# Layer 0 attention: keys projected in score order, values permuted by a matmul, exponentials stored with heads innermost

**Profiler page.** One profiled execution on the slowest core, in us unless ns is written; L12 is line 12 of the kernel. 1 busy time (PEld: TensorE's weight loads), 2 busy tenths in 40 slices (PEclk: granted clock), 3 DMA queues, 4 the chain that ended last, 5 costly groups with the idle time before them and its releaser, 6 DMA issues. The chain is left out here.

```text
span 823.8 us, 16196 instructions
## 1 busy us (share of the span) xinstructions
PE 691.5 (84%) x5215; PEld 536.4 (65%) x5215; DVE 565.8 (69%) x1179; ACT 508.5 (62%) x1161; POOL 326.8 (40%) x332
## 2 busy tenths in 40 slices
PE   4367667559999999995997999999999829999990
PEld 2245445437877888884785888888888616676760
DVE  7689899985688878767865467888878643333333
ACT  3677787627887888882554577777777504444440
POOL 3545566672203222201221343655665441323230
PEclk9856887857999999997998599999999959999996
DMA  4695444311577776504000002402110011111105
GB/s 121 147 222 129 85 93 103 60 21 44 141 149 150 149 149 128 136 1 138 3 1 0 10 5 85 148 13 70 45 48 19 15 39 35 41 43 43 42 22 153
DMA packets 121687, 62.63 MB, mean 76 GB/s; under 512 B 66051, under 2 KB 109958, under 8 KB 121489
## 3 DMA queue, kind: packets, MB, share of 16 engines
q1 hardware_dynamic: 117232, 56.44, 29.6%
q0 software_dynamic: 2272, 4.27, 1.4%
q10 hardware_dynamic: 2112, 1.05, 0.4%
HBM read 41.15 MB, written 19.99 MB: 74 GB/s over the span
## 5 line engine op out<-in xcount | busy, mean ns | idle before, releaser
L1017 DVE TENSOR_TENSOR b_in_lo<-b_inner,b_in_hi 128x512 fp32r<-128x512 f32 x128 | 97.2, 793 | 42.5 <-ACT b_in_hi L958 42.3
L970 ACT ACTIVATE b_inner<-b_up,b_b_now 128x512 f32<-128x512 f32 x128 | 87.7, 688 | 32.8 <-PE b_up L720 31.4
L608 POOL TENSOR_TENSOR a_prob<-a_expd,a_rtotal 128x1024 f32<-128x1024 f32 x32 | 75.7, 2366 | 52.8 <-DVE a_rtotal L522 52.8
L1785 ACT ACTIVATE f_expd<-f_s,f_negmax 128x128 f32<-128x128 f32 x256 | 90.4, 371 | 8.6 <-DVE f_negmax L1883 8.6
L2030 DVE TENSOR_TENSOR f_expd<-f_expd,f_t 128x512 f32<-128x512 f32 x39 | 26.8, 688 | 84.7 <-PE f_t L1739 84.7
L1609 PE MATMUL f_s<-kT,qT 64*128 64x128 f32 x512 | 78.4, 298 | 2.7 <-ACT f_expd L1785 2.7
L958 ACT ACTIVATE b_in_hi<-b_inner 128x512 fp32r<-128x512 f32 x128 | 79.9, 633 | 0.0
L1583 POOL DMA_INDIRECT expert_rows<-f_prob,f_val x39 | 38.3, 982 | 97.2 <-DVE f_prob L2037 97.2
L1609 PEld LDWEIGHTS f_s<-kT,qT 64*128 64x128 f32 x512 | 65.8, 199 | 13.4 <-issue 9.3
L519 DVE TENSOR_REDUCE a_total<-a_expd 128x64 f32<-128x1024 f32 x32 | 62.8, 1962 | 8.0 <-ACT a_expd L561 8.0
L1878 DVE COPY_PREDICATED_SCALAR f_s<-f_mask,f_fill 128x512 f32 x64 | 48.0, 750 | 27.1 <-issue 26.6
(11 more groups left out here) (251 smaller groups left out, 1795.5 us busy)
## 6 DMA issues: line engine op xcount, KB each, us to landing
b_gate_rows<-gate_rows SPq DMA_DIRECT2D x8, 1024.0 KB, 8.2
sorted_rows<-b_empty SPq DMA_DIRECT2D x11, 726.0 KB, 14.0
kn<-k_parts SPq DMA_DIRECT2D x16, 288.0 KB
qn<-q_parts SPq DMA_DIRECT2D x16, 288.0 KB
b_w<-in_W_dram SPq DMA_DIRECT2D x14, 256.0 KB, 7.6
f_val<-sorted_rows SPq DMA_DIRECT2D x39, 66.0 KB, 1.8
kT<-in_Wg_dram SPq DMA_DIRECT2D x1, 2048.0 KB, 8.1
qT<-in_Wu_dram SPq DMA_DIRECT2D x1, 2048.0 KB, 9.4
```

What stands on the lines that cost most here:

```text
L608: g.tensor_tensor(prob[:, b, :, half * HT:half * HT + HT], expd[:, b, half, :, :], rtotal[:, half, :].unsqueeze(1).broadcast_to([P, H, HT] ...
L970: a.activation(inner[:, k % 2, c, :], up_ps[:, c, :], ACT.Gelu, bias=b1_now[:, b, c:c + 1]).then_inc(innered, 1)
L1017: v.tensor_tensor(in_lo[:, k % 2, c, :], inner[:, k % 2, c, :], in_hi[:, k % 2, c, :].bitcast(F32), ALU.subtract).then_inc(in_lo_done, 1)
L1785: ins = a.activation(expd[:, q, j, :], s_ps[:, q % 2, j, :], ACT.Exp, bias=negmax[:, q, j:j + 1], accum_out=total[:, q, j:j + 1])
```

**Starting point.**

| what | value |
|---|---|
| median of 3 runs | 826.27 us (821.51 to 829.66) |
| the profiled execution: its own time, and its span | 825.56 us, 823.8 us |
| VectorE busy over the whole span | 565.8 us (69%) |
| ScalarE busy over the whole span | 508.5 us (62%) |
| GpSimd busy over the whole span | 326.8 us (40%) |
| stage of the first attention's loop | about 36 to 172 us |
| VectorE, ScalarE, GpSimd busy in 104 to 126 us | 20.91, 16.68, 13.78 of 22 us |
| share of the 16 DMA engines in 36 to 60 us, and in 104 to 126 us | 0.96, 0.44 |

**Reference program.**

```python
def _L0_xattn_ref(q, k, v, Wq, bq, Wk, bk, Wv, bv, Wo, bo):
    qh = (q @ Wq + bq).reshape(n, H, t, D)      # n=16, H=16, t=128, D=8
    kh = (k @ Wk + bk).reshape(n, H, t, D)      # a plain reshape, no transpose
    vh = (v @ Wv + bv).reshape(n, H, t, D)
    scores = jnp.einsum('nhtd,nhsd->nhts', qh, kh) / jnp.sqrt(jnp.float32(HID))
    attn = jax.nn.softmax(scores, axis=1)       # over the heads
    out = jnp.einsum('nhts,nhsd->nhtd', attn, vh).reshape(n, t, H * D)
    return out @ Wo + bo

x = x + _L0_xattn_ref(_layernorm(x), ctx, ctx, ...)
x = x + _L0_ffn_ref(_layernorm(x), ...)
x = x + _L1_xattn_ref(_layernorm(x), ctx, ctx, mask, ...)
x = x + _L1_ffn_ref(_layernorm(x), ...)
```

**Patch.** Keys are projected with the tokens of each batch in another order, so that the loaded kn is used by the score matmul directly, as columns with a step of 16; ScalarE's arrangement and the tile kh go away. The key places of a batch therefore stand in another order, and the values are brought into the same order: they are loaded as rows (val_rows), multiplied on TensorE by a 0/1 matrix `swap`, and copied by ScalarE from PSUM into val. The exponentials are stored with heads innermost. The keys of batch n+2 are now loaded when the scores of batch n are done, together with its queries, and the values of batch n ahead of the output shuffle of n-2. The projection's PSUM tile is single, its other bank holds the permuted values, and the residual add has moved forward in VectorE's body.

```diff
-                    t.matmul(k_ps[:, k % 2, :], wk[:], ctxT[:, k * GT:k * GT + GT],
+                    t.matmul(k_ps[:, k % 2, :], wk[:],
+                             ctxT[:, k * GT:k * GT + GT].rearrange("p (n h b) -> p n b h", h=H, b=RT),
                              start=True, stop=True).then_inc(k_mm, 1)
...
 def load_values(eng, keep, n, b):
     src = keep["v_dram"][bass.ds(n, 1)].rearrange("n (h b) (l d) -> (b l) (n h) d", b=RT, d=DH)
-    eng.dma_start(keep["val"][:, b, :, 0:DH], src).then_inc(keep["val_in"][b], 16)
+    eng.dma_start(keep["val_rows"][:, b, :, :], src).then_inc(keep["val_in"][b], 16)
...
-        expd = sb("a_expd", [P, 2, 2, H, HT])
+        expd = sb("a_expd", [P, 2, 2, HT, H])
...
-        y_ps = ctx.enter_context(nc.psum_tensor("a_y", [P, 2, GT], F32))
+        y_ps = ctx.enter_context(nc.psum_tensor("a_y", [P, GT], F32))
+        w_ps = ctx.enter_context(nc.psum_tensor("a_w", [P, GT], F32))
... SyncE
-                sp.wait_ge(keyed, 1)
-                load_keys(sp, keep, 2, 0)
                 def body(n, b):
-                    if isinstance(n, int) and n == 1:
+                    if isinstance(n, int) and n == 2:
                         sp.wait_ge(keep["kqv_out"][1], SENT)
-                    if not isinstance(n, int) or n + 3 < NB:
-                        sp.wait_ge(keyed, n + 2)
-                        load_keys(sp, keep, n + 3, 1 - b)
                     if not isinstance(n, int) or n + 2 < NB:
                         sp.wait_ge(scored, 2 * n + 2)
+                        load_keys(sp, keep, n + 2, b)
                         load_queries(sp, keep, n + 2, b)
                     if past(n, 2):
+                        sp.wait_ge(swapped, n - 1)
+                        load_values(sp, keep, n, b)
                         shuffle(n - 2, b)
-                        load_values(sp, keep, n, b)
... TensorE
                 def scores(n, b, half):
-                    t.wait_ge(keyed, n + 1)
+                    t.wait_ge(k_in[b], n * 8 + (16 - 8 * b))
                     t.wait_ge(q_in[b], n * 8 + (16 - 8 * b))
+                    keys = kn[:, b, :, :].rearrange("k l t -> k (l t)")
                     for h in range(H):
                         cols = slice(RT * h, RT * h + RT)
                         ins = t.matmul(s_ps[:, half, h, :],
-                                       kh[:, b, h, :, :],
+                                       keys[:, h:PIECES * T:H],
                                        qn[:, b, half * HJ:half * HJ + HJ, cols],
                                        start=(h % 8 == 0), stop=False, skip_group_check=True)
...
+                def swap_keys(n, b):
+                    t.wait_ge(val_in[b], n * 8 + (16 - 8 * b))
+                    if past(n, 1):
+                        t.wait_ge(valued, n)
+                    t.matmul(w_ps[:, 0:D], swap[:], val_rows[:, b, :, :], start=True, stop=True).then_inc(swapped, 1)
                 def body(n, b):
                     for half in range(2):
                         shift(n, half)
                         if past(n, 1):
                             mix(n - 1, 1 - b, half)
+                        if half == 1:
+                            swap_keys(n, b)
                         if not isinstance(n, int) or n + 1 < NB:
                             t.wait_ge(exped, 2 * n + half + 1)
                             scores(n + 1, 1 - b, half)
... VectorE
-                    v.tensor_reduce(total[:, half, :], expd[:, b, half, :, :].rearrange("p h t -> p t h"),
-                                    AX.X, ALU.add).then_inc(summed, 1)
+                    v.tensor_reduce(total[:, half, :], expd[:, b, half, :, :], AX.X, ALU.add).then_inc(summed, 1)
... ScalarE
-                    a.activation(expd[:, b, half, :, :], s_ps[:, half, :, :], ACT.Exp,
+                    a.activation(expd[:, b, half, :, :].rearrange("p t h -> p h t"), s_ps[:, half, :, :], ACT.Exp,
                                  scale=float(D) ** -0.5).then_inc(exped, 1)
...
-                def arrange_keys(n, b):
-                    a.wait_ge(k_in[b], n * 8 + (16 - 8 * b))
+                def copy_values(n, b):
+                    a.wait_ge(swapped, n + 1)
                     if past(n, 2):
-                        a.wait_ge(scored, 2 * n - 2)
-                    a.activation(kh[0:KS, b, :, :, :],
-                                 kn[:, b, :, :].rearrange("k l (h b) -> k h b l", b=RT),
-                                 ACT.Copy).then_inc(keyed, 1)
+                        a.wait_ge(mixed, 2 * n - 2)
+                    a.activation(val[:, b, :, 0:DH], w_ps[:, 0:D].rearrange("p (h d) -> p h d", d=DH),
+                                 ACT.Copy).then_inc(valued, 1)
...
                     exponentials(n, b, 1)
-                    if not isinstance(n, int) or n + 2 < NB:
-                        arrange_keys(n + 2, b)
+                    copy_values(n, b)
... GpSimd
-                    g.tensor_tensor(prob[:, b, :, half * HT:half * HT + HT], expd[:, b, half, :, :],
+                    g.tensor_tensor(prob[:, b, :, half * HT:half * HT + HT],
+                                    expd[:, b, half, :, :].rearrange("p t h -> p h t"),
                                     rtotal[:, half, :].unsqueeze(1).broadcast_to([P, H, HT]),
                                     ALU.mult).then_inc(probed, 1)
```

More of the change, by code:

```diff
@@ L278, in _ @@
                 v.memset(keep["qn"][:], 0.0).then_inc(rows_zero, 1)
-                v.memset(keep["kh"][:], 0.0).then_inc(rows_zero, 1)
+                v.memset(keep["kn"][:], 0.0).then_inc(rows_zero, 1)
                 v.memset(keep["val"][:], 0.0).then_inc(rows_zero, 1)
@@ L332, in load_keys @@
                      ap=[[PIECES * T, PARTS * DH], [D * T, PARTS], [1, PIECES * T]])
-    eng.dma_start(keep["kn"][:, b, :, :], rolled).then_inc(keep["k_in"][b], 16)
+    eng.dma_start(keep["kn"][0:KS, b, :, :], rolled).then_inc(keep["k_in"][b], 16)
 def attend_layer0(nc, io, keep):
@@ L349, in sem @@
             return nc.alloc_semaphore(n)
-        x, ident, kh, kn, qn, val = (keep[name] for name in ("x", "ident", "kh", "kn", "qn", "val"))
+        x, ident, kn, qn, val = (keep[name] for name in ("x", "ident", "kn", "qn", "val"))
+        val_rows, swap = keep["val_rows"], sb("a_swap", [P, P])
         k_in, q_in, val_in = keep["k_in"], keep["q_in"], keep["val_in"]
@@ L367, in attend_layer0 @@
         biased, identr_done = sem("a_biased"), sem("a_identr_done")
-        keyed = sem("a_keyed")
+        swap_zero, swap_done = sem("a_swap_zero"), sem("a_swap_done")
+        swapped, valued = sem("a_swapped"), sem("a_valued")
         scored, maxed, shifted, exped = sem("a_scored"), sem("a_maxed"), sem("a_shifted"), sem("a_exped")
@@ L464, in mix @@
                     if half == 0:
-                        t.wait_ge(val_in[b], n * 8 + (16 - 8 * b))
+                        t.wait_ge(valued, n + 1)
                         if past(n, 2):
@@ L476, in project @@
                     t.wait_ge(oT_in[b], n * 32 + (64 - 32 * b))
-                    if past(n, 2):
-                        t.wait_ge(x_done, n - 1)
-                    t.matmul(y_ps[:, b, 0:D], oT[:, b, :], wo[:], start=True, stop=True).then_inc(yed, 1)
+                    if past(n, 1):
+                        t.wait_ge(x_done, n)
+                    t.matmul(y_ps[:, 0:D], oT[:, b, :], wo[:], start=True, stop=True).then_inc(yed, 1)
+                def swap_keys(n, b):
+                    t.wait_ge(val_in[b], n * 8 + (16 - 8 * b))
+                    if past(n, 1):
+                        t.wait_ge(valued, n)
+                    t.matmul(w_ps[:, 0:D], swap[:], val_rows[:, b, :, :], start=True, stop=True).then_inc(swapped, 1)
                 scores(0, 0, 0)
                 scores(0, 0, 1)
+                t.wait_ge(swap_done, 1)
                 def body(n, b):
@@ L526, in residual @@
                     v.tensor_tensor(x[:, bass.ds(n, 1), :], x[:, bass.ds(n, 1), :],
-                                    y_ps[:, bass.ds(b, 1), 0:D], ALU.add).then_inc(x_done, 1)
+                                    y_ps[:, 0:D].unsqueeze(1), ALU.add).then_inc(x_done, 1)
                 def body(n, b):
                     maximum(n, 0)
+                    if past(n, 4):
+                        residual(n - 4, b)
                     if past(n, 1):
@@ L535, in body @@
                     totals(n, b, 0)
-                    if past(n, 4):
-                        residual(n - 4, b)
                 v.wait_ge(biased, 1)
@@ L570, in copy_out @@
                                  ACT.Copy).then_inc(ot_done, 1)
-                def arrange_keys(n, b):
-                    a.wait_ge(k_in[b], n * 8 + (16 - 8 * b))
+                def copy_values(n, b):
+                    a.wait_ge(swapped, n + 1)
                     if past(n, 2):
-                        a.wait_ge(scored, 2 * n - 2)
-                    a.activation(kh[0:KS, b, :, :, :],
```

(16 more changed lines are left out.)

**Effect.** The kernel now needs 1.8% more time.

The changed kernel took 841.26 us (median of 4 runs, 835.32 to 844.79), the kernel before 826.21 us beside it (821.51 to 829.66). The ratio is 1.018, with a 95% interval of 1.010 to 1.026: slower by about 15 us.

What follows compares the result with a forecast made beforehand. The prediction had VectorE bounding the first attention before, then took 7.1 us a batch: 8 us gained over 12 batches, 3 at the start, 1 in the tail, so 826.3 - 12 = 814 us, range 802 to 825.

Steps and rivals of the forecast that it cites:

- A batch at 7.1 us: First attention's loop: a batch falls from 7.80 to 7.1 us, 0.7 us gained in each of 12 batches, 8 us.
- VectorE's saving: First attention's loop: a total falls from 1.96 to about 1.2 us, so VectorE needs about 6.1 us a batch.
- GpSimd at half as much again: First attention's loop: GpSimd, reading exponentials with a step, goes from 4.7 to 7.1 us a batch, an estimate.
- The value load on a loop: First attention's loop: value load issue, landing, wait behind keys and queries, permutation and scores make some 7 us.
- TensorE's strided loads of the keys: First attention's loop: with GpSimd's product at 4 us, they lengthen it to 8 us or more a batch, 828 in all.
- A head start of 3 us: Start of the first attention: scores no longer wait for a 3.80 us arrangement; 3 us counted as gain.

**Why the prediction was wrong.**

The forecast was 814 us, a gain of 12; the change cost 15. The main cause: a batch of the first attention became a serial path through several engines that is longer than what VectorE needed before, 8.71 us against 7.66, and 16.2 us over the stage. The change made the instructions on that path longer (an exponential 1.91 instead of 1.02 us, a group of scores 1.16 to 1.21 instead of 0.64 to 1.03 us) and put new waits on it, while what it saved lay on engines that then idled. With the exponentials written contiguously (which leaves them in the wrong places, so that kernel shows a cost and is not usable), the residual add put back at the end and the permutation moved behind the scores, the stage took 116.7 instead of 135.0 us (118.8 before the change), and the kernel 818.08 us against 823.54 for the kernel before on the same chip.

- **A batch at 7.1 us: VectorE needs 6.1, GpSimd 7.1 and the value load's loop some 7, and the largest sets the time.** This was the step that failed. VectorE's saving came as forecast, 1.96 to 1.21 us a total, but a sum of one engine's work is only a lower bound, and the loop that the time hung on was not in the list. In the changed kernel's trace a shift, an exponential and a group of scores follow one another twice a batch, since each half's score bank is single, and with the projection that is 8.82 us. With heads innermost put alone into the kernel before, VectorE was relieved in the same way, and the kernel went from 821.29 to 842.67 us; ScalarE there had 8.2 us of work in a batch of 9.09, the arrangement and the longer exponentials among it.
- **The exponential was left at its old 1.02 us.** The prediction priced the step where GpSimd reads and not where ScalarE writes. Written contiguously again, and nothing else changed, it was back at 1.02 us and the stage was 7.4 us shorter; in the stage's first batch, which has no other loop beside it, 8.44 us became 6.68. The profile of before held the hint: the key arrangement, ScalarE's one operation with a large step in SBUF, took 3.80 us for 2048 numbers, 1.86 ns each, while the exponential took 1.02 us for 1024, 1.00 ns each. The Trainium skill says of SBUF (page "SBUF — State Buffer", section "Door 1: The DMA port swizzle") that consecutive accesses to one 16-byte line run at full rate and each new line costs. These runs agree for ScalarE's write with a step of 64 bytes (1.91 against 1.02 us) and VectorE's read with 256 (1.96 against 1.21 us).
- **GpSimd at half as much again, 7.1 us a batch.** It took 2.89 us for 2.37, 22% more, 5.8 us a batch: no bound as an engine, but a link of the second loop. The Trainium skill gives about 50% for reads with a step above 8 bytes, in kernels written for GpSimd's own cores (page "GPSIMD Engine Reference", section "Performance pitfalls for Q7 kernels"). This trace shows 22% for GpSimd's product of two inputs, one of them with a step of 64 bytes, and the measurement decides.
- **The value load on a loop, some 7 us.** The mechanism was right, and so were its terms, but they were added up wrongly: issues of 1.8, landing of 2.9 and 2 more behind the keys and queries, 1.3 for permutation and scores make 8.0 us, not 7. That is more than the 7.8 us of a batch before the change, so the prediction's own terms gave no gain in the loop. Where this loop was bare, with the write contiguous and the residual add at the end, it took 7.9 us once around and the stage 123.5 us; taking the permutation off it gave 6.8 us. In the changed kernel the other loops were longer, and TensorE's matmuls waited only 0.4 us in all for the value loads.
- **The residual add was not priced.** Moved forward, it makes VectorE wait about 3 us a batch for the projection ahead of the total that GpSimd needs. This closes the second loop (residual add, total, product, mix, permutation, scores, projection), 8.5 us where it was bare. Put back alone it gave 4.4 us of the stage but nothing clear in the whole (840.68 us), and with the contiguous write 4.1 us of the stage more than the write alone.
- **TensorE's strided loads of the keys were only named as a risk.** Taking neighbouring columns alone gave 8.9 us of the stage, the largest single gain, a part of it by a higher granted clock (0.76 for 0.61).
- **A head start of 3 us.** The first exponential came 2.2 us later, not earlier. The arrangement ahead of the scores is gone, but VectorE's first maximum then waited 7.4 us for GpSimd's bias add, which started at 39.0 us instead of 36.4, behind the building of the 0/1 matrix (0.7 us) and a later start of the stage. The first keys' store was issued 1.3 us later (24.08 against 22.78 us): the key projection, which now reads its tokens with a step, took 7.67 instead of 6.74 us.

The gains can't be summed into shares: contiguous write and neighbouring columns gave 7.4 and 8.9 us alone and 12.0 together, since a second loop of nearly the same length stood behind the first. The change without its new layout of the exponentials was by itself 12.6 us of stage and 1.4% of the whole slower than the kernel before.

What stays open is the share of TensorE's clock. Over the loop the granted clock was 0.77 before and 0.61 after, and in the windows answer it stood at 0.50 (the level of 1.2 GHz) from 46 to 94 us. The columns are the window, its length, busy us of PE, PEld, DVE, ACT and POOL, the granted clock, DMA share and GB/s; first before, then changed.

```profile
62.00:78.00 16.00, 10.33 (x202) 7.71 (x202) 15.01 (x14) 12.23 (x8) 9.47 (x4) 0.71 0.60 132
```

```profile
62.00:78.00 16.00, 13.37 (x191) 9.31 (x189) 10.29 (x12) 8.85 (x8) 11.13 (x4) 0.50 0.52 122
```

With neighbouring key columns it was 0.76 again. No run held the clock still, and why it fell was not shown. But the stage's first batch ran at 0.50 in both kernels, so it compares them at one clock. The exponentials that open the first and the second batch, first before, then changed:

```profile
44.02 1.02 ACT L561 ACTIVATE a_expd<-a_s 128x1024 f32<-128x1024 f32 x1
...
51.86 1.01 ACT L561 ACTIVATE a_expd<-a_s 128x1024 f32<-128x1024 f32 x1
```

```profile
46.20 1.88 ACT L571 ACTIVATE a_expd<-a_s 128x1024 f32<-128x1024 f32 x1 [7.60 <-PE a_s L458]
...
54.64 1.95 ACT L571 ACTIVATE a_expd<-a_s 128x1024 f32<-128x1024 f32 x1 [2.21 <-PE a_s L458]
```

That is 7.84 against 8.44 us, a loss of 0.6 us at the same clock, where the loss over the whole stage was 1.05 us a batch. So more than half of it does not need the clock, by an estimate from this one batch; how the rest divides between the clock and the loops that start later stays open.

**What to carry to other kernels.**

Before work is taken off the busiest engine, write down the loops: from each single buffer, follow who waits for whom once around, and add up the instructions on it. If such a loop is nearly as long as the busy engine's time, the gain ends there, and an instruction on it that gets longer is paid for. Check the sum of a loop's terms too: here they made 8.0 us and were taken as 7. A layout change has a writer and several readers: price each at its new step, the writer first if it is on the loop. And place a step that waits for a far engine (here the residual add) behind the work that others need.

**What the runs showed that I had not expected.**

- ScalarE's write of 1024 fp32 numbers with a step of 64 bytes took 1.91 us against 1.02 contiguous, on both kernels where it was tried.
- Weight loads of bf16 with a step of 32 bytes made 16 score matmuls take 1.16 to 1.21 us wherever the changed kernel ran them in the stretch read above, while contiguous loads gave 0.63 or 1.06 us, by the clock: the step took away what the higher clock gives.
- A 64 KB load went from 2.9 to 4.2 us to landing (medians) when it was issued right behind 576 KB of the same queue; no run changed this order alone.
- Undoings of two parts that shorten the same loop gave 12.0 us where their single gains add up to 16.3.
